# Second attention of a two-layer kernel: whole query parts spread by transfers, expert outputs combined batch by batch, and the last rows prepared in the last step

**Trace summary.** The page is one execution under the profiler, slowest core; times in us unless marked ns, Lnnn a source line. Parts: engine busy times, 40 slices in busy tenths (PEclk is TensorE's granted clock), DMA queues, the critical chain, the costliest instruction groups (busy, mean ns, idle before and its releaser), DMA issues.

```text
span 655.5 us, 8456 instructions
## 1 busy us (share of the span) xinstructions
PE 570.4 (87%) x2750; PEld 455.0 (69%) x2750; DVE 375.1 (57%) x803; ACT 209.3 (32%) x413; POOL 87.0 (13%) x100
## 2 busy tenths in 40 slices
PE   5878898989893559888786789999999999999996
PEld 5744897979792334545443558888888888888885
DVE  4958210111112687676763666676767676767675
ACT  4662232323231227444453512222222222222221
POOL 5001422222233731111100100000000000000000
PEclk9988799999997558787888999999999999999999
DMA  6980266676701100000200044434343334344431
GB/s 208 370 292 13 62 224 225 206 244 198 239 24 30 50 19 18 8 10 8 82 0 1 8 106 113 112 114 111 113 112 112 113 113 112 116 109 117 117 97 65
DMA packets 28038, 71.89 MB, mean 110 GB/s; under 512 B 5100, under 2 KB 16556, under 8 KB 26994
## 3 DMA queue, kind: packets, MB, share of 16 engines
q1 hardware_dynamic: 22386, 64.03, 31.0%
q0 software_dynamic: 2496, 4.67, 3.2%
q10 hardware_dynamic: 3136, 2.95, 1.4%
HBM read 62.90 MB, written 7.48 MB: 107 GB/s over the span
## 4 chain that ended last, share of the span: by engine, by line
PE 72%; DVE 16%; issue 4%; ACT 3%; DMA 3%; ACTq 1%; SPq 0%; DVEq 0%; POOL 0%; POOLq 0%
PE bank L977 27%; PE bank L988 13%; PE bank L777 9%; PE bank L766 8%; PE bank L863 3%; DVE mxs L1532 3%; DVE qs L1523 2%; PE bank L835 2%; PE bank L846 2%; ACT qs L1164 1%; PE bank L728 1%; DMA X<-in_x 1%; DVE qs L1548 1%; DVE X L1506 1%; PE bank L882 1%
## 5 line engine op out<-in xcount | busy, mean ns | idle before, releaser
L977 PE MATMUL bank<-xts,pws 128*128 128x512 f32 x792 | 190.4, 389 | 2.7 <-DVE sg L1668 2.7
L977 PEld LDWEIGHTS bank<-xts,pws 128*128 128x128 f32 x792 | 148.5, 188 | 34.4 <-DVE sg L1668 3.6
L988 PE MATMUL bank<-its,pws 128*128 128x512 f32 x396 | 100.5, 389 | 0.6 <-DVE its L1677 0.6
L988 PEld LDWEIGHTS bank<-its,pws 128*128 128x128 f32 x396 | 74.2, 188 | 16.4 <-DVE its L1677 1.0
L777 PE MATMUL bank<-hh,ew 128*128 128x192 f32 x352 | 72.3, 330 | 3.8 <-ACT hh L1135 3.8
L766 PE MATMUL bank<-xsT,ew 128*128 128x192 f32 x352 | 72.9, 333 | 2.0 <-DVE xsT L1467 1.0
L1627 DVE TENSOR_TENSOR pws<-pw,pws 128x768 fp32r<-128x768 f32 x33 | 31.6, 958 | 65.2 <-ACT pws L1218 65.2
L1218 ACT ACTIVATE pws<-pw 128x768 fp32r<-128x768 f32 x33 | 27.9, 846 | 128.3 <-DMA pw<-in_pairs 128.3
L1135 ACT ACTIVATE hh<-bank,ew 128x192 f32<-128x192 f32 x88 | 36.7, 421 | 97.0 <-PE bank L766 81.4
L777 PEld LDWEIGHTS bank<-hh,ew 128*128 128x128 f32 x352 | 59.8, 192 | 5.3 <-ACT hh L1135 5.3
L1243 ACT ACTIVATE sg<-bank 128x512 f32<-128x512 f32 x66 | 38.9, 591 | 77.0 <-PE bank L977 77.0
(11 more groups left out here) (231 smaller groups left out, 561.1 us busy)
## 6 DMA issues: line engine op xcount, KB each, us to landing
ew<-in_experts SPq DMA_DIRECT2D x8, 2822.5 KB, 11.8
wb<-rwT_d SPq DMA_DIRECT2D x66, 256.0 KB, 4.3
pw<-in_pairs SPq DMA_DIRECT2D x33, 384.0 KB, 3.4
slot_y<-yg SPq DMA_DIRECT2D x1, 3456.0 KB, 26.6
slot_y<-ys ACTq DMA_DIRECT2D x16, 96.0 KB, 10.0
xs<-rows SPq DMA_DIRECT2D x12, 96.0 KB, 10.8
rows_x<-XN SPq DMA_DIRECT2D x2, 512.0 KB, 7.5
qs<-qs SPq DMA_DIRECT2D x8, 128.0 KB, 2.3
```

The costliest lines, as they stand in the source:

```text
L977: mm = pe.matmul(bank[4 + 2 * n + h][:, :], pws[a][:, w, at:at + P], xts[x][:, k, h * HALF:(h + 1) * HALF], start=(k == 0 and (a, x) == PA ...
L988: mm = pe.matmul(bank[2 * n + h][:, :], pws[a][:, w, at:at + P], its[x][h][:], start=False, stop=stop and (a, x) == PASSES[-1], skip_group ...
```

**Old kernel.**

| | before |
|---|---|
| time, median of 3 runs | 664.46 us (659.43 to 669.49) |
| profiled execution, its own time | 657.36 us |
| its span | 655.5 us |
| PE busy | 570.4 us (87%) |
| DVE busy | 375.1 us (57%) |
| ACT busy | 209.3 us (32%) |
| POOL busy | 87.0 us (13%) |
| mean granted TensorE clock | 0.93 |

**Task.**

```python
x = x + _L0_xattn_ref(_layernorm(x), ctx, ctx, ...)
x = x + _L0_ffn_ref(_layernorm(x), ...)        # 8 experts, 2 per row, weighted sum of outputs
x = x + _L1_xattn_ref(_layernorm(x), ctx, ctx, Wq, Wk, Wv, Wfc, bfc)
x = x + _L1_ffn_ref(_layernorm(x), ...)        # 64 experts, 8 per row, and a shared one

# _L1_xattn_ref: 32 query heads of width 8, 8 key/value groups
qh = (q @ Wq.T).reshape(N, S, 32, 8).transpose(0, 2, 1, 3)
kh = (k @ Wk.T) in 8 groups, repeated 4 times; vh likewise from v
attn = softmax(einsum('bhqd,bhkd->bhqk', qh, kh) / sqrt(8))
out = einsum('bhqk,bhkd->bhqd', attn, vh)
return out.reshape(N, S, 256) @ Wfc.T + bfc

# _L1_ffn_ref: routing
logits = x @ gate_w.T
topv, topi = top_k(logits, 8); weights = softmax(topv)
```

**Modification.**

- Query parts: ScalarE copies the whole 128x256 query tile once into `qh` (rounded), VectorE writes the whole remainder once into `ql`, and transfers bring each quarter of 32 partitions to its place in `qs`: eight transfers of high parts by SyncE, four of low parts by SyncE for the first two batches, and by GpSimd from the third on. The scores wait per quarter.
- The shifts (maxima into `qs`) are made by ScalarE in four operations, not by VectorE in two.
- The outputs of the first layer's experts are combined batch by batch; those of batches 4 to 7 inside steps 0 to 3, not all at once in step 0.
- GpSimd makes the inverse roots of the norms (add and power) for batches 3 to 7 and for the norms before the routing; it also adds the bias of the projection to the residual, in place of a matmul with one row.
- In the last step, the rows of batches 0 to 5 are normalised and those of batches 0 to 3 transposed; the logits are made in two halves.
- The order inside a step is changed on all engines.

`high_parts(n)` is 32n + 16 min(n, 2) and `low_parts(n)` is 16(n - 2): the counts of landed transfers.

```diff
-        GATHERS = ((0,), (1,), (2, 3), (4, 5, 6, 7))
+        GATHERS = ((0,), (1,), (2,), (3,), (4, 5), (6, 7))
         f_gt = sems("f_gt", len(GATHERS))
+        gathered = {b: n for n, batches in enumerate(GATHERS) for b in batches}
...
+            def spread_queries(b):
+                q, at = qs[b % SETS], b % 2
+                sp.wait_ge(b_qh, b + 1)
+                if b >= SETS:
+                    sp.wait_ge(b_st, GROUPS * (b - SETS + 1))
+                for j in range(GH):
+                    if b > 0:
+                        sp.wait_ge(b_qd[j], high_parts(b))
+                    for part in range(2):
+                        sp.dma_start(q[part * RD:(part + 1) * RD, :, j, :].bitcast(F32),
+                                     qh[at][j * RD:(j + 1) * RD, :].bitcast(F32).rearrange("p (c q) -> p c q", c=GC))\
+                            .then_inc(b_qd[j], 16)
+                if b < EARLY:
+                    sp.wait_ge(b_ql, b + 1)
+                    for j in range(GH):
+                        sp.dma_start(q[2 * RD:QK, :, j, :].bitcast(F32),
+                                     ql[at][j * RD:(j + 1) * RD, :].bitcast(F32).rearrange("p (c q) -> p c q", c=GC))\
+                            .then_inc(b_qd[j], 16)
 
             for b in range(B):
-                repeat_high(b)
+                spread_queries(b)
...
+            def add_bias(b):
+                pool.wait_ge(b_ln, b + 1)
+                pool.tensor_tensor(X[:, b, :], X[:, b, :], bfb[:], ALU.add).then_inc(b_xb, 1)
+
+            def spread_low(b):
+                pool.wait_ge(b_ql, b + 1)
+                if b >= SETS:
+                    pool.wait_ge(b_st, GROUPS * (b - SETS + 1))
+                for j in range(GH):
+                    if b > EARLY:
+                        pool.wait_ge(b_qp[j], low_parts(b))
+                    pool.dma_start(qs[b % SETS][2 * RD:QK, :, j, :].bitcast(F32),
+                                   ql[b % 2][j * RD:(j + 1) * RD, :].bitcast(F32).rearrange("p (c q) -> p c q", c=GC))\
+                        .then_inc(b_qp[j], 16)
+
+
+            def gather_outputs(b):
+                for k in range(TOPK):
+                    pool.indirect_dma_start(
+                        yg[k][:, b, :], None, slot_y, bass.IndirectOffsetOnAxis(sli[:, k, b:b + 1], 0),
+                        bounds_check=NT * SLOTS - 1, oob_is_err=False).then_inc(f_gt[gathered[b]], 16)
+
+            def inverse_root(b):
+                pool.wait_ge(n_var, 2 * B + b + 1)
+                pool.tensor_scalar(veps[:, b:b + 1], mv[:, b, 1:2], EPS, None, ALU.add).then_inc(b_rt, 1)
+                pool.wait_ge(b_rt, 2 * (b - POOLED) + 1)
+                pool.tensor_tensor(rstd[:, b:b + 1], veps[:, b:b + 1], half8[:, b:b + 1], ALU.pow).then_inc(b_rt, 1)
+
+            def last_root(b):
+                pool.wait_ge(m_var, b + 1)
+                pool.tensor_scalar(veps[:, b:b + 1], mv[:, b, 1:2], EPS, None, ALU.add).then_inc(b_rt, 1)
+                pool.wait_ge(b_rt, LAST + 2 * b + 1)
+                pool.tensor_tensor(rstd[:, b:b + 1], veps[:, b:b + 1], half8[:, b:b + 1], ALU.pow).then_inc(b_rt, 1)
+
+            gather_outputs(0)
+            gather_outputs(1)
+            spread(0)
+            gather_outputs(2)
+            gather_outputs(3)
+            spread(1)
+            gather_outputs(4)
+            gather_outputs(5)
+            spread(2)
+            gather_outputs(6)
+            gather_outputs(7)
+            inverse_root(3)
+            spread_low(2)
+            add_bias(0)
+            inverse_root(4)
+            add_bias(1)
             for b in range(SETS, B):
                 spread(b)
+                spread_low(b)
+                if b + 2 < B:
+                    inverse_root(b + 2)
+                add_bias(b - 1)
+                if b > B - 3:
+                    last_root(b - B + 2)
+            add_bias(B - 1)
+            for b in range(2, B):
+                last_root(b)
 
 
             pool.wait_ge(m_xh, 2)
...
-                    pe.wait_ge(b_qd, 16 * (b + 1))
-                    pe.wait_ge(b_ql, GH * (b + 1))
+                if u < GH:
+                    pe.wait_ge(b_qd[u], high_parts(b + 1))
+                    if b >= EARLY:
+                        pe.wait_ge(b_qp[u], low_parts(b + 1))
...
-                pe.matmul(bank[6][:, D:2 * D], cst[0:1, C_ONES:C_ONES + P], bfr[:], start=True, stop=False)
                 for m in range(2):
-                    mm = pe.matmul(bank[6][:, D:2 * D], on[b % 2][:, m, :], wfT[:, m, :], start=False, stop=(m == 1))
+                    mm = pe.matmul(bank[6][:, D:2 * D], on[b % 2][:, m, :], wfT[:, m, :], start=(m == 0), stop=(m == 1))
                 mm.then_inc(b_fc, 1)
 
+            def turn_final(b):
+                if b == 0:
+                    pe.wait_ge(b_mx, GROUPS * B)
+                if b == B // 2:
+                    pe.wait_ge(b_sm, GH * B)
+                    pe.wait_ge(b_e, GROUPS * B)
+                pe.wait_ge(m_ln, b + 1)
+                for k in range(KC):
+                    mm = pe.transpose(bank[FINAL[b // 4][k]][:, (b % 4) * P:(b % 4 + 1) * P], L[:, b, k * P:(k + 1) * P],
+                                      ident)
+                if b % 4 == 3:
+                    mm.then_inc(m_t, 1)
+
+            def final_logits(h):
...
             def attention_step(t):
-                if t > 0:
-                    turn_sums(t - 1)
-                for u in (2, 3):
+                def pair(u):
                     by_key(t, u)
                     if t + 1 < B:
                         score(t + 1, u)
+
                 if t + 2 < B:
-                    turn_rows(t + 2)
-                by_key(t, 4)
-                if t + 1 < B:
-                    score(t + 1, 4)
+                    queries(t + 2)
+                pair(2)
+                if t > 0:
+                    turn_sums(t - 1)
+                pair(3)
+                pair(4)
+                pair(5)
+                weigh(t, 0)
+                if t + 3 < B:
+                    turn_rows(t + 3)
+                pair(6)
                 if t > 0:
                     turn_heads(t - 1)
+                pair(7)
+                if t == B - 1:
+                    for b in range(B // 2):
+                        turn_final(b)
+                weigh(t, 1)
                 if t + 2 < B:
-                    queries(t + 2)
-                by_key(t, 5)
-                if t + 1 < B:
-                    score(t + 1, 5)
-                weigh(t, 0)
-                by_key(t, 6)
-                if t + 1 < B:
-                    score(t + 1, 6)
-                if t > 0:
-                    project(t - 1)
-                by_key(t, 7)
-                if t + 1 < B:
-                    score(t + 1, 7)
-                weigh(t, 1)
+                    score(t + 2, 0)
                 if t + 1 < B:
                     turn_maxima(t + 1)
                 if t + 2 < B:
-                    score(t + 2, 0)
                     score(t + 2, 1)
+                if t > 0:
+                    project(t - 1)
                 if t + 1 < B:
                     by_key(t + 1, 0)
                     by_key(t + 1, 1)
...
             turn_sums(B - 1)
+            for b in range(B // 2, B - 2):
+                turn_final(b)
             turn_heads(B - 1)
+            pe.wait_ge(m_ts, 2)
+            final_logits(0)
+            turn_final(B - 2)
             project(B - 1)
-
-
-            transpose_rows(L, m_t, m_ln)
+            turn_final(B - 1)
             pe.wait_ge(m_ts, 4)
-            for b in range(B):
-                for k in range(KC):
-                    mm = pe.matmul(bank[2 + b // 4][:, (b % 4) * R2:(b % 4 + 1) * R2], XT[:, k, b * P:(b + 1) * P],
-                                   gw2[:, k, :], start=(k == 0), stop=(k == KC - 1))
-            mm.then_inc(m_z, 1)
+            final_logits(1)
...
             def query_high(b):
                 act.wait_ge(b_q, b + 1)
+                if b > 1:
+                    for j in range(GH):
+                        act.wait_ge(b_qd[j], high_parts(b - 1))
+                act.activation(qh[b % 2][:], bank[7][:, 0:D], ACT.Copy).then_inc(b_qh, 1)
+
+            def shifts(b):
+                act.wait_ge(b_mt, b + 1)
                 if b >= SETS:
                     act.wait_ge(b_st, GROUPS * (b - SETS + 1))
                 for j in range(GH):
-                    act.activation(qs[b % SETS][0:RD, :, j, :], bank[7][j * RD:(j + 1) * RD, 0:D]
-                                   .rearrange("p (c q) -> p c q", c=GC), ACT.Copy).then_inc(b_qh, 1)
+                    act.activation(qs[b % SETS][QK:P, :, j, :], bank[7][QK:P, D:2 * D]
+                                   .rearrange("p (c q) -> p c q", c=GC), ACT.Copy,
+                                   scale=cst[QK:P, C_JCOL + j:C_JCOL + j + 1]).then_inc(b_sm, 1)
...
-                for u in range(4):
+                exponentials(t, 0)
+                exponentials(t, 1)
```

(216 more changed lines are left out.)

29 lines of the change are left out of this document (10 added, 19 removed).

**Effect.** The kernel now needs 4.4% less time.

| | before | after |
|---|---|---|
| time, median | 662.42 us | 631.04 us (628.66 to 632.68) |
| ratio | | 0.9555 (95% interval 0.9513 to 0.9596) |
| profiled execution, its span | 655.5 us | 628.1 us |

A forecast was written before the change was run, and what follows sets the result against it. The prediction took the chain through ScalarE's and VectorE's query parts to bound the steps, with neither TensorE nor VectorE saturated. Savings of 17, 2 and 5 us, sum 24, less 2 for new waits, gave 642 us, range 630 to 654.

The forecast's parts named there:

- Whole parts instead of quarters: Middle steps of the second attention: four ScalarE copies and four VectorE subtractions, 3.3 us, become one of each, about 0.8 us.
- Transfers hide behind the step: Second attention steps: transfers repeat the query parts, asked for early in the step and needed about 10 us later.
- The rival: Steps: GpSimd's low transfers, about 1 us each, land too late; 2 us more per step, about 672 us; chance 0.05.
- The step: Second attention: TensorE, about 11.3 us of work, sets steps near 12.3 us; 2.4 us saved in each of seven, 17 us.
- VectorE's work: Second attention steps: VectorE drops from 10.87 to about 9.5 us, plus 1.7 us in steps that combine a batch.
- Ahead of the steps: Before the steps: combining four batches and their statistics (5.1 us) leaves the path, some 3 us of transfer waits come; 2 us saved.
- From the last step to the loop of experts: At the end: table load, early norms, half the logits and maxima leave the path, GpSimd's roots give about 1 us; 5 us saved.
- The table load and the early norms: At the end: the table load (1.19 us) and the norms of the early rows (1.70 us) leave the path.
- The half of the logits: At the end: half of the logits leaves the path, 1.9 of 3.80 us.

**Why the prediction was right, and where terms of it missed.**

**Main cause.** The kernel went from 662.4 to 631.0 us because a step of the second attention shrank from 14.8 to 10.6 us (means of five steps). The largest piece of that is that the query parts no longer take four ScalarE and four VectorE operations per batch in the middle of the step. With these quarters alone put back into the changed kernel it took 651.7 us, so 20.7 of the 31.4 us are lost again (the ratios to the kernel before are 0.9878 and 0.9555, which are 3.4% apart). In a step of that variant, quarters take 12.64 us at a granted clock of 1.00 and about 14.2 us at 0.88, against 10.68 us at 1.00 with whole parts: some 2.0 us at full clock, the rest is TensorE's clock. But the 20.7 us are not the gain of whole parts by themselves. Put alone into the kernel before, they brought 7 us, and all the rest of the change, with quarters, brought 9 us. Some 15 of the 31 us, give or take 7 by the intervals of the ratios, come only when both are there.

**Whole parts instead of quarters: right.** The forecast priced eight operations of about 0.4 us on 32 partitions against two on 128, at about 0.4 us each as well. A ScalarE copy of 32 partitions took 376 ns and one of 128 took 385; on VectorE it was 422 against 392. The Trainium skill, "ScalarE: Activation LUTs", section "What ACT_TABLE_LOAD costs", says that ScalarE takes one element per cycle in each lane, with a fixed part of 186 ns; by that rule the two copies cost the same, and the trace agrees.

**Transfers hide behind the step: right, with less to spare than forecast.** They were expected to be asked for early and needed about 10 us later. The first score that needs them starts 6.3 us after the whole copy is done (274.80 to 281.08). In the middle steps no wait of TensorE on them is seen. The rival, in which GpSimd needs 1 us for each low transfer and the kernel goes to 672 us, did not occur: one took 556 ns, and GpSimd was busy 5.99 us of 10.68. Only ahead of the steps did TensorE wait for the first low parts: the first scores started 7.3 us after the whole copy was done (217.50 to 224.79), where before they started 4.1 us after the first quarter was (217.10 to 221.16). That is the 3 us that the forecast had. Much of it is the order of asking: the low parts were ready at 218.72, but SyncE was busy until 222.75 asking for the eight transfers of high parts, and asked for the low ones only behind them, 1.86 us before the first landed:

```profile
217.51 5.24 SPq L510 DMA_DIRECT2D qs<-qh  x8
```

The Trainium skill, "DMA: Bandwidth & Descriptors", section "Rules for kernel authors", advises to issue a transfer early and wait for it late; the steps agree with it, and the first batch shows the price where there is nothing to compute meanwhile (TensorE idle for 5.66 us).

**The step was mis-sized, for the clock.** The forecast took 2.4 us off each of seven steps (17 us), with TensorE needing 11.3 us of work. The six steps between the by-key matmuls of batches 1 and 7 gave 23.0 us, 3.8 each; with step 0 it is 28.9 us, where the forecast had 17, or 22 with the combination counted below. TensorE needed 9.70 us, not 11.3. The 11.3 came from a step at a granted clock of 0.88 (12.04 us of work, less 0.7); in the step at 1.00 the kernel before needed 10.84. The low clock (0.86 in the mean of five steps) was taken as a given, though it was a result of the very waits that the change removed: TensorE stood idle for 1.54 and 0.93 us around the start of each slow step, and its score matmuls then ran at 0.43 us instead of 0.23 for some microseconds. With three and two useless matmuls in these two waits the kernel before got 1.3% faster (ratio 0.9866, 0.9814 to 0.9919), its granted clock rose to 1.00 and its steps fell from 14.8 to 13.5 us. So about 1.4 of the 4.2 us by which the mean of five steps shrank were clock. VectorE's work was mis-sized too: 9.5 us, and 11.2 in the steps that combine a batch, were forecast and 9.1 measured in those, as the 9.5 took off the subtractions (1.3 us) but not the shifts (1.3 us), which moved away from it too.

**The other part of a step is order and small work.** Whole parts alone in the old order gave 12.3 us steps at full clock, not 10.7, and took 653.2 us, 0.8% below before. The remaining 1.6 us per step at full clock belongs to the rest of the change: the shifts on ScalarE (0.4 us per step and 3.0 us in all when put back), the bias matmul (0.7 us of TensorE), and the new order, in which a score and a projection fill the wait for the shifts. The last two, the batch-wise combination and the roots on GpSimd were not run apart, so their shares are open.

**Ahead of the steps: missed.** 2 us were to be saved there: 5.1 us for the combination of batches 4 to 7, less 3 us of new waits for transfers. The waits came, but that combination does not lie ahead of the steps: in the kernel before it started at 237.51 us, inside step 0, whose by-key matmuls started at 235.80. So the stretch from the first combination to these matmuls got 3.1 us longer (25.19 to 28.31), and step 0 got 5.9 us shorter (18.06 to 12.15). Both together gave 2.8 us, where the forecast's 2 us and its 2.4 for step 0 make 4.4. How much of the 5.9 us is the moved combination was not measured apart.

**From the last step to the loop of experts: the sum right by luck.** 5 us were forecast for the work behind the steps, and 4.7 measured, but only 2.3 of these lie behind the last step's products with the values, where the forecast had them (34.0 us from there to the loop before, 31.7 after). The table load and the early norms did leave the path. The half of the logits did not pay: the second 16 matmuls took 3.69 us, as the 32 had taken 3.80, since its granted clock was 0.50, after 2.74 us of idle time on TensorE. The other 2.4 us came from the last step itself (from the by-key matmuls of batch 7 to the end of those products, 9.7 before and 7.3 after).

**The loop of experts: missed.** The forecast did not speak of it, and it grew by 2.7 us with unchanged code. TensorE now waits 4.75 us for the routing weights, where it had waited 2.73 us, and its first 12 matmuls then took 5.49 us instead of 3.04. With the output banks zeroed a second time in that wait they took 3.04 us, and from there to the end the kernel took 271.9 us instead of 274.5; its median was 1.6 us lower, with overlapping single runs. Before, the zeroing matmuls themselves were slow (5.40 us for eight against 3.70) and so filled the wait.

**What to carry to other kernels.**

Where an engine off the matmul path makes many narrow operations out of one wide tile, make one wide operation and let transfers place the parts, if the consumer comes some microseconds later, and ask first for the part that is waited for. When a stage has idle time on TensorE between bursts, do not take its matmul time as work: read the granted clock of single steps, and take the length of a step at full clock as the base of the sum. A few matmuls into a free bank, no longer than the wait, test cheaply whether the clock costs anything, and overlong ones give the gain back.

**What the runs showed of the hardware.**

- The clock fell after short waits inside a busy loop (1.54 and 0.93 us in a step of 14.8 us): the four steps that began with them had 0.79 or 0.88 and took 13.96 to 16.00 us, the one that began with 0.31 and 0.92 us had 1.00 and took 13.50. Equal waits did not always give an equal clock: in the changed kernel with quarters, steps with the same waits within 0.04 us had 0.88 twice and 1.00 between. A granted clock of 0.50, as from 214 to 238 us of the kernel before, is the lower of the two levels, 1.2 GHz instead of 2.4; we read values between as means, since single score matmuls of such a step took either 0.43 or 0.23 us. The Trainium skill, "TensorE: Matmul & The Clock Gate", section "HAM oscillation — how this bites in real kernels", describes a kernel in whose loop waits for data of about 3 to 5 us bring the clock down again and again. The steps of the kernel before show the same with the shorter waits named here.
- A wait that gets longer can cost twice: after 4.75 us of idle time instead of 2.73 the next 12 matmuls took 2.45 us more, and with the wait filled down to 1.49 us they took 3.04 us again. In two variants of the changed kernel they took 4.34 and 4.46 us after waits of 4.73 and 4.58 us.
- ScalarE's four shifts, with a scale taken from a column of SBUF, took 454 ns each, against 376 ns for copies of the same shape with none.
- GpSimd's power of one column (128x1) took 0.57 us, with 0.22 us for the addition ahead of it.
